# An attention kernel's hand-over between two phases: order of the last chunk, one step on another engine, extra small matmuls on TensorE

## The chip, the core and the metric

The kernel runs on one core of a Trainium2 chip. The metric is the device time of one execution in microseconds (us), the median of several runs. Engines are named as in the profile: PE (TensorE matmuls), PEld (its weight loads), DVE (VectorE), ACT (ScalarE), POOL (GpSimd), SP (SyncE, here only a DMA queue).

## What is computed

Input `x` is 4 x 1024 x 128 in f32. Three residual steps follow each other:

```python
x = x + 0.5 * ffn(layernorm(x), w_gate, w_up, w_down)
x = x + attention(layernorm(x), Wq, Wk, Wv, memory, memory_norm, memory_weight)
x = x + 0.5 * ffn(layernorm(x), w_gate, w_up, w_down)
# ffn: h = silu(x @ wg.T) * (x @ wu.T); h @ wd.T      (hidden width 384)
# attention, 16 query heads of width 8, 8 key and value heads:
scores = einsum('bsnd,btnd->bnst', q, k) / sqrt(8); a_dot = softmax(scores) @ v
sigma_q = elu(q); a_mem = (sigma_q @ memory) / (sigma_q @ memory_norm)
out = a_dot * (1 - w) + a_mem * w;  w = sigmoid(memory_weight)
```

## The kernel before

The work has three phases, and each engine has its own instruction stream; the streams meet at semaphores. What an engine does next is set by the order in which the code is written out, nothing is scheduled.

**Phase 1** (lines "phase1" on each engine) takes the 4096 rows of x in 8 chunks of 512. For each chunk it does the first feed-forward step (`ffn_up`, `ffn_tanh`, `ffn_hidden`, `ffn_down`, `ffn_residual`), the second layernorm (`proj_moments` on DVE, `proj_scale` on POOL, `proj_normalise` on ACT, `proj_transpose` on PE, `proj_xn` on ACT), the projections (`proj` on PE), the split of q and k into a rounded part and a residue (`proj_first` on ACT, `proj_residues` on DVE), elu(q) (`q_neg` = min(q,0), `q_exp` = exp(q_neg), `q_elu` = max(q_exp - 1, q)) and the memory read-out (`memory_product` on PE, `memory_read` on DVE). The steps of neighbouring chunks are interleaved. q and k go through DRAM to the layout that attention needs.

**Phase 2** runs over 32 pairs of batch and key head. A pair has two query heads (g = 0, 1) and 8 blocks of 128 queries. The softmax subtracts a row maximum, so for each block and head PE first makes a 128 x 1024 tile of scores in the PSUM tensor `wide[g]`, with two matmuls of 512 columns each (`max_scores`), and DVE reduces it to 128 maxima (`row_maxima`, one TENSOR_REDUCE). This is called a tile of maxima here. Its matmuls use 60 rows of the array: g = 0 the lower half, g = 1 the upper. The maxima become operand rows (`split_max` on POOL, `turn_max` on DVE, `m_to_operand` by DMA), so that the second pass of scores (`scores` on PE, 64 rows) comes with the maximum subtracted; ACT takes exp; `weigh_values` on PE multiplies with v (128 rows, 32 columns). The maxima run 5 blocks ahead of the scores. A `max_scores` tile waits until DVE has reduced the tile that held the same `wide[g]`.

**The hand-over** lies between them. The first pair needs all of its maxima before its first score, so 22 tiles of maxima stand ahead of the loop. They are numbered 1 to 22 here. PE makes tiles 1 and 2 inside the last step of phase 1 and the others by `first_scores` (a count of 4 is two tiles), between the last steps of the last chunk but one (`before`) and the last chunk (`last`): the memory product of `before`, then the transposes, the projections and the memory product of `last`. DVE has the same order with `first_maxima`. The chunk's q goes through PSUM tensor `read_b` (`q_b`), and `tr_b`, `y_b` are the banks 4 and 5. After tile 18 DVE turns the first pair's maxima (`turn_max(0)`); the loop's first scores wait for them (`m_in`). In the loop's first two rounds of the first pair (i = 0 and 1) four tiles of maxima are made per round instead of two, so tiles 23 to 30 belong to these rounds.

`stay_warm(n, out)` issues n matmuls of the identity with itself (128 rows, 128 columns, f32), whose results nobody reads. In the kernel before there is one such call, 18 of them at the very start.

Of the kernel before, what the change touches and what calls it, by code (L numbers as in the profile page):

```python
# [29 lines left out]
CHUNKS = B * S // CH  # L30
TILES = S // P
# [9 lines left out]
START = 3  # L41
# [15 lines left out]
def build(nc, x, wq, wk, wv, memory, memory_norm, memory_weight, wg_t, wu_t, wd_t, out):  # L57
# [10 lines left out]
    with ctx:  # L68
# [70 lines left out]
        t_b, pv_b = banks[4:7], banks[7]  # L139
# [40 lines left out]
        def at(n, c, k):  # L180
            return c * n + k
# [7 lines left out]
        def do(step, pair, h, k, *more):  # L189

            c = chunk(pair, h, k)
            if c is not None:
                step(*c, *more)
# [5 lines left out]
        def chunk_loop(eng, body):  # L199


            for pair in (-1, 0):
                body(pair, 0)
                body(pair, 1)
            with eng.Fori(1, CHUNKS // 2 - 1) as pair:
                body(pair, 0)
                body(pair, 1)
            body(CHUNKS // 2 - 1, 0)
            body(CHUNKS // 2 - 1, 1)
# [318 lines left out]
        def _(act):  # L528
# [43 lines left out]
            def proj_first(pair, h):  # L572

                act.wait_ge(spilled[h], at(32, pair, CREDIT))
                act.wait_ge(q_ps, at(2, pair, h + 1))
                act.activation(q_p[:, h, 0, :].bitcast(f32r), q_b[:, :], ACT.Copy).then_inc(q1_done, 1)
                act.wait_ge(k_ps, at(2, pair, h + 1))
                act.activation(k_p[:, h, 0, :].bitcast(f32r), k_b[:, 0:CH // 2], ACT.Copy).then_inc(k1_done, 1)
                act.wait_ge(v_ps, at(2, pair, h + 1))
                if isinstance(pair, int) and pair == 0 and h == 0:  # L580
                    act.wait_ge(ones_set, 1)
                for m in range(TPC):
                    o = (h * TPC + m) * VW
                    i = act.activation(v_all[:, bass.ds(pair * HEADS_KV, HEADS_KV), o:o + DH],
                                       tr_b[:, KV * m:KV * m + KV].rearrange("p (j d) -> p j d", d=DH), ACT.Copy)
                i.then_inc(v_sb, 1)

            def proj_second(pair, h):
                act.wait_ge(q_min, at(2, pair, h + 1))
                act.activation(q_exp[:, :], q_neg[:, :], ACT.Exp).then_inc(q_expd, 1)  # L590

            def phase1(pair, h):
                do(lambda *c: ffn_tanh(f1, *c, 1), pair, h, 0)
# [43 lines left out]
        def _(dve):  # L637
# [70 lines left out]
                moments(lambda m: x1_c[:, h, m, :], st6b, mvb[:, :, :], ln2, at(4, pair, 2 * h))  # L708

            def proj_residues(pair, h):  # L710
                dve.wait_ge(q1_done, at(2, pair, h + 1))
                dve.tensor_scalar(q_neg[:, :], q_b[:, :], 0.0, None, ALU.min).then_inc(q_min, 1)
                dve.tensor_tensor(q_p[:, h, 1, :].bitcast(f32r), q_b[:, :], q_p[:, h, 0, :], ALU.subtract
                                  ).then_inc(q2_done, 1)
                dve.wait_ge(k1_done, at(2, pair, h + 1))
                dve.tensor_tensor(k_p[:, h, 1, :].bitcast(f32r), k_b[:, 0:CH // 2], k_p[:, h, 0, :], ALU.subtract
                                  ).then_inc(k2_done, 1)
# [80 lines left out]
            def phase1(pair, h):  # L798
                do(proj_elu, pair, h, -2)
                do(lambda *c: ffn_hidden(f1, *c, 1), pair, h, 0)  # L800
                do(lambda *c: ffn_hidden(f1, *c, 2), pair, h, 0)
                do(memory_read, pair, h, -2)
                if isinstance(pair, int) and 2 * pair + h == CHUNKS - 1:
                    first_maxima(0, 2)
                if not (isinstance(pair, int) and pair < 0):
                    do(lambda *c: ffn_moments(f1, *c), pair, h, 2)
                do(lambda *c: ffn_hidden(f1, *c, 0), pair, h, 1)
                do(lambda *c: ffn_residual(f1, *c), pair, h, 0)
                do(proj_residues, pair, h, -1)
                do(proj_moments, pair, h, 0)  # L810


            chunk_loop(dve, phase1)
# [54 lines left out]
        def _(pe):  # L868
# [63 lines left out]
            def stay_warm(n, out, eye=ident):  # L932


                for _ in range(n):
                    mm(out[:, 0:P], eye[:, :], eye[:, :], start=True, stop=True)
# [15 lines left out]
                if half == 1:  # L952
                    i.then_inc(a_ready, 1)

            def first_scores(start, end):

                for n in range(start, end):
                    max_scores(0, 0, 0, n // (4 * TILES), n // 4 % TILES, n % 4)

            def phase1(pair, h):  # L960
                do(lambda *c: ffn_up(f1, *c, 1), pair, h, 0)
# [39 lines left out]
                    m.then_inc(pv_done, 1)  # L1001

            chunk_loop(pe, phase1)
            before, last = (CHUNKS // 2 - 1, 0), (CHUNKS // 2 - 1, 1)
            first_scores(4, 8)
            memory_product(*before)
            proj_transpose(*last)
            first_scores(8, 12)
            proj(*last)
            first_scores(12, 20)  # L1010
            memory_product(*last)
            first_scores(20, 4 * (TILES + 1))
            pe.wait_ge(am_done, CHUNKS)
            pe.wait_ge(v_sb, CHUNKS)
            first_scores(4 * (TILES + 1), 4 * (TILES + START))

            def pairs(it, first, last):
                for u in range(SLOTS):
                    J = it * SLOTS + u
                    for i in range(TILES):  # L1020
                        n, st = tiles_ahead(first, u, i)[0]
                        across = without_maxima(last, u, i)
                        for q in range(2 * GROUP):
                            scores(J, u, i, q, across)
                            if not across:
                                max_scores(it, u, J, n, st, q)
                            if q % 2 == 1:
                                if i == 1:
                                    for part in range(q // 2 * GROUP):
                                        weigh_values(J, u % 2, 0, part, without_maxima(last, u, 0))  # L1030
                                elif i > 1:
                                    weigh_values(J, u % 2, i - 1, q // 2, without_maxima(last, u, i - 1))
                                elif not (first and u == 0):
                                    weigh_values(J - 1, (u - 1) % 2, TILES - 1, q // 2,
                                                 u > 0 and without_maxima(last, u - 1, TILES - 1))
                        for n, st in tiles_ahead(first, u, i)[1:]:
                            for q in range(2 * GROUP):
                                max_scores(it, u, J, n, st, q)

                        if last and u == 2 and i == 5:  # L1040
                            pe.wait_ge(a_used, 2 * TILES * PAIRS)
                            ffn_transpose(f3, 0, 0, banks[2])
                        if last and u == 2 and i == 6:
                            ffn_up(f3, 0, 0, 0)
# [35 lines left out]
```

## Time and profile before

| what | us |
|---|---|
| median of 3 runs | 867.82 |
| the runs | 868.09, 867.82, 863.61 |
| the profiled execution's own time | 863.83 |
| its span, first to last instruction | 862.0 |

The profile is of one execution, nearer to the lowest of the three runs than to the two others. It has a busy time for each engine, the clock granted to PE in slices of the span, a chain of waits, and groups of instructions. PE is busy for 98% of the span and DVE for 89%; a busy PE is not one at its peak, since a matmul at half clock is busy twice as long. So the granted clock has to be read beside it: it is at full speed except between 111 and 153 us, in the hand-over.

### The profile page before, as it was taken

Reading aid. Unit: us, or ns where it says so; the run is one execution under the profiler, and the core shown is the slowest. Engines: PE = TensorE matmul, PEld = TensorE weight load, DVE = VectorE, ACT = ScalarE, POOL = GpSimd, SP = SyncE. Lnnn points to the kernel's source line nnn. Section 1 sums busy time; section 2 is a strip of 40 time slices with the busy share of each in tenths; the row PEclk is TensorE's granted clock in tenths of the full one; section 3 lists DMA queues with packets and bytes.
Section 4 is the critical chain, followed back from the end, with each engine's and each line's share of the span. In section 5 each row is a group of like instructions: output and inputs, shape, how many; then the busy total and the mean of one; then the engine's idle time right before and its main releaser. Section 6 shows DMA issues by size and latency. Waiting matters only on the chain.

```text
span 862.0 us, 18088 instructions
## 1 busy us (share of the span) xinstructions
PE 842.4 (98%) x7028; PEld 373.0 (43%) x7028; DVE 764.9 (89%) x972; ACT 644.4 (75%) x1247; POOL 246.6 (29%) x563
## 2 busy tenths in 40 slices
PE   7999979999999999999999999999999999999997
PEld 5566644333333333333333333333333333434655
DVE  5788789999999999999999999999999999932675
ACT  3665422788888888888888888888888888987442
POOL 7343320022233332222222222333222233323320
PEclk9999975999999999999999999999999999999999
DMA  3223221010100000000111000000000000000011
GB/s 109 75 89 127 90 100 35 13 35 31 31 27 27 27 28 28 28 28 27 29 34 36 31 31 28 28 27 28 28 27 28 27 30 26 2 3 2 25 37 37
DMA packets 32825, 32.28 MB, mean 37 GB/s; under 512 B 11432, under 2 KB 26600, under 8 KB 32744
## 3 DMA queue, kind: packets, MB, share of 16 engines
q1 hardware_dynamic: 32456, 30.78, 11.5%
q8 instruction: 54, 0.88, 0.4%
q10 hardware_dynamic: 288, 0.39, 0.2%
q14 instruction: 27, 0.22, 0.1%
HBM read 21.73 MB, written 8.39 MB: 35 GB/s over the span
## 4 chain that ended last, share of the span: by engine, by line
PE 94%; DVE 3%; ACT 1%; DMA 0%; POOL 0%; issue 0%; DVEq 0%; ACTq 0%
PE read_b L998 33%; PE bank L985 27%; PE read_b L985 12%; PE wide L887 5%; PE bank L900 5%; PE wide L888 5%; PE wide L950 4%; DVE m_neg L770 2%; PE read_b L914 1%; PE bank L920 1%; PE bank L876 1%; PE bank L907 1%; PE read_b L928 1%; DMA x_n<-x 0%; PE read_b L916 0%; ACT xn_hat L538 0%
## 5 line engine op out<-in xcount | busy, mean ns | idle before, releaser
L770 DVE TENSOR_REDUCE m_neg<-wide 128x1 f32<-128x1024 f32 x512 | 611.5, 1216 | 13.2 <-PE wide L950 12.0
L614 ACT ACTIVATE probs<-bank 128x512 f32<-128x512 f32 x704 | 398.8, 597 | 70.6 <-PE bank L985 30.6
L950 PE MATMUL wide<-k_op,q_op 60*128 60x512 f32 x1024 | 385.9, 460 | 5.4 <-DVE m_neg L770 5.4
L998 PE MATMUL read_b<-probs,v 128*32 128x256 f32 x4096 | 321.2, 391 | 0.1
L985 PE MATMUL bank<-q_op,k_op 64*128 64x512 f32 x704 | 292.8, 451 | 0.1
L614 ACT ACTIVATE probs<-read_b 128x512 f32<-128x512 f32 x320 | 190.4, 595 | 43.5 <-PE read_b L985 30.1
L985 PEld LDWEIGHTS bank<-q_op,k_op 64*128 64x128 f32 x704 | 120.6, 185 | 148.5 <-ACT probs L614 121.6
L950 PEld LDWEIGHTS wide<-k_op,q_op 60*128 60x128 f32 x1024 | 157.6, 189 | 25.1 <-DVE m_neg L770 22.3
L998 PEld LDWEIGHTS read_b<-probs,v 128*32 128x32 f32 x4096 | 84.2, 108 | 170.6 <-ACT probs L614 132.2
L985 PE MATMUL read_b<-q_op,k_op 64*128 64x512 f32 x320 | 143.5, 448 | 0.0
L469 POOL TENSOR_TENSOR r_sum<-o_s,neg 128x16 f32<-128x16 f32 x32 | 93.3, 2915 | 23.2 <-DVE o_s L796 23.2
L985 PEld LDWEIGHTS read_b<-q_op,k_op 64*128 64x128 f32 x320 | 59.4, 186 | 65.3 <-ACT probs L614 63.4
L461 POOL COPY v<-v_all 128x72 f32<-128x72 f32 x32 | 8.0, 250 | 255.9 <-PE read_b L998 255.9
L677 DVE SCALAR_TENSOR_TENSOR gated<-th,wide 128x512 f32<-128x512 f32 x48 | 32.6, 679 | 40.3 <-ACT th L566 40.0
L449 POOL CAST m_hi<-m_neg 128x16 bf16<-128x16 f32 x32 | 6.3, 197 | 194.1 <-DVE m_neg L770 194.1
L566 ACT ACTIVATE th<-wide 128x512 f32<-128x512 f32 x48 | 28.5, 594 | 40.7 <-PE wide L888 40.5
L887 PE MATMUL wide<-x_t,w_f 128*128 128x512 f32 x96 | 51.1, 614 | 2.8 <-ACT x_t L559 1.4
L888 PE MATMUL wide<-x_t,w_f 128*128 128x512 f32 x96 | 49.0, 592 | 0.0
L900 PEld LDWEIGHTS bank<-w_f,hid 128*128 128x128 f32 x384 | 44.8, 192 | 5.5 <-issue 5.5
L900 PE MATMUL bank<-w_f,hid 128*128 128x128 f32 x384 | 45.6, 275 | 0.5 <-DVE hid L680 0.5
L680 DVE TENSOR_TENSOR hid<-gated,wide 128x512 f32<-128x512 f32 x48 | 33.0, 687 | 1.7
L796 DVE STREAM_TRANSPOSE o_s<-read_b 128x512 f32<-128x512 f32 x32 | 22.6, 706 | 8.5 <-PE read_b L998 8.5
(90 smaller groups left out, 426.3 us busy)
## 6 DMA issues: line engine op xcount, KB each, us to landing
q_op<-q_spill SPq DMA_DIRECT2D x64, 128.0 KB
k_op<-k_spill SPq DMA_DIRECT2D x128, 64.0 KB
q_spill<-q_p SPq DMA_DIRECT2D x8, 512.0 KB
q_op<-m_rows SPq DMA_DIRECT2D x248, 4.0 KB
x_n<-x SPq DMA_DIRECT2D x8, 256.0 KB, 2.9
x_r<-x SPq DMA_DIRECT2D x8, 256.0 KB, 3.5
k_spill<-k_p SPq DMA_DIRECT2D x8, 256.0 KB
out<-out_c SPq DMA_DIRECT2D x8, 256.0 KB, 2.3
```

Of the source, the lines that this page charges most:

```text
L469: pool.tensor_tensor(r_sum[:, :, :], o_s[:, par, :, :, DH], neg_16[:, :, :], ALU.pow).then_inc(o_norm, 1)
L566: act.activation(th[:, n % 2, :], gate_b[n % 2][:, :], ACT.Tanh, scale=TANH_SCALE).then_inc(f.th, 1)
L614: act.activation(probs[:, i % 2, g, 4 * half:4 * half + 4, :].rearrange("p t s -> p (t s)"), t_b[(4 * i + q) % 3][:, :], ACT.Exp, scale=SM ...
L677: dve.scalar_tensor_tensor(gated[:, n % 2, :], th[:, n % 2, :], 1.0, gate_b[n % 2][:, :], ALU.add, ALU.mult).then_inc(f.gated, 1)
L680: dve.tensor_tensor(hid[:, h, k, :], gated[:, n % 2, :], up_b[n % 2][:, :], ALU.mult).then_inc(f.hidden, 1)
L770: dve.tensor_reduce(m_neg[:, par, g, st:st + 1], wide[g][:, :], AX.X, ALU.max, negate=True).then_inc(a_used, 1)
L887: mm(gate_b[n % 2][:, :], w_f[:, 0, P * k:P * k + P], x_t[:, h, :], start=True, stop=True)
L888: mm(up_b[n % 2][:, :], w_f[:, 1, P * k:P * k + P], x_t[:, h, :], start=True, stop=True).then_inc(f.gu, 1)
L900: i = mm(y_b[:, P * m:P * m + P], hid[:, h, k, P * m:P * m + P], w_f[:, 2, P * k:P * k + P], start=(m == 0 and k == 0), stop=(m == TPC - 1 ...
L950: i = mm(wide[g][:, 512 * half:512 * half + 512], q_op[rows, slot, P * st:P * st + P], k_op[rows, slot, 512 * half:512 * half + 512], star ...
L985: mm(t_b[idx % 3][:, :], k_op[rows, u, P * i:P * i + P], q_op[rows, u, 512 * half:512 * half + 512], start=True, stop=True).then_inc(t_rea ...
L998: m = mm(pv_b[VPAD * b:VPAD * b + VPAD, CH // 2 * g:CH // 2 * g + CH // 2], v9[:, par, i, :], probs[:, i % 2, g, :, SQ * b:SQ * b + SQ], s ...
```

## The change

Three edits, all of them written into the instruction streams by hand.

1. On DVE, in the last chunk's step alone, `proj_moments` of the last chunk stands ahead of `proj_residues` of the chunk before it.
2. In every chunk `q_neg` is made by ACT (Relu of -q, so the exp gets scale -1), behind the rounded part of q; DVE only waits for it (`q_min`).
3. On PE one `stay_warm` matmul stands behind each tile of maxima from tile 3 to tile 22, three more ahead of the memory product of `before`, two more ahead of the last projections, and one behind each of the second tiles of round i = 0 in the loop (two in all). PE waits once for the last residual before it writes to `y_b`. And the last chunk's transposes stand behind tiles 5 and 6; before they stood ahead of them.

```diff
@@ ACT, proj_first / proj_second
                 act.activation(q_p[:, h, 0, :].bitcast(f32r), q_b[:, :], ACT.Copy).then_inc(q1_done, 1)
+                act.activation(q_neg[:, :], q_b[:, :], ACT.Relu, scale=-1.0).then_inc(q_min, 1)
...
-                act.activation(q_exp[:, :], q_neg[:, :], ACT.Exp).then_inc(q_expd, 1)
+                act.activation(q_exp[:, :], q_neg[:, :], ACT.Exp, scale=-1.0).then_inc(q_expd, 1)
@@ DVE, proj_residues
-                dve.wait_ge(q1_done, at(2, pair, h + 1))
-                dve.tensor_scalar(q_neg[:, :], q_b[:, :], 0.0, None, ALU.min).then_inc(q_min, 1)
+                dve.wait_ge(q_min, at(2, pair, h + 1))
@@ DVE, phase1
-                do(proj_residues, pair, h, -1)
-                do(proj_moments, pair, h, 0)
+                if isinstance(pair, int) and 2 * pair + h == CHUNKS - 1:
+                    proj_moments(pair, h)
+                    proj_residues(pair, h - 1)
+                else:
+                    do(proj_residues, pair, h, -1)
+                    do(proj_moments, pair, h, 0)
@@ PE, first_scores
-            def first_scores(start, end):
+            def first_scores(start, end, warm=0):
                 for n in range(start, end):
                     max_scores(0, 0, 0, n // (4 * TILES), n // 4 % TILES, n % 4)
+                    if n % 2 == 1:
+                        stay_warm(warm, y_b)
@@ PE, between the phases
+            pe.wait_ge(f1.res, CHUNKS)
-            first_scores(4, 8)
+            first_scores(4, 8, 1)
+            stay_warm(3, y_b)
             memory_product(*before)
+            first_scores(8, 12, 1)
             proj_transpose(*last)
-            first_scores(8, 12)
+            stay_warm(2, y_b)
             proj(*last)
-            first_scores(12, 20)
+            first_scores(12, 20, 1)
             memory_product(*last)
-            first_scores(20, 4 * (TILES + 1))
+            first_scores(20, 4 * (TILES + 1), 1)
...
-            first_scores(4 * (TILES + 1), 4 * (TILES + START))
+            first_scores(4 * (TILES + 1), 4 * (TILES + START), 1)
@@ PE, pairs
                                 max_scores(it, u, J, n, st, q)
+                                if i == 0 and q % 2 == 1:
+                                    stay_warm(1, pv_b)
```

PE from the last chunk's projections on, in the kernel before (4 matmuls of L950 are two tiles):

```order
L920 MATMUL bank<-wv_s,xn_t 128x64 x4
L950 MATMUL wide<-k_op,q_op 128x512 x4
L928 MATMUL read_b<-mem_s,q_elu 128x130 x4
L907 MATMUL bank<-ident,xn_hat 128x128 x4
L950 MATMUL wide<-k_op,q_op 128x512 x4
L914 MATMUL read_b<-xn_t,wq_s 128x512
```

The same place in the changed kernel (L954 are the maxima, L940 the extra matmuls, L911 the transposes):

```order
L924 MATMUL bank<-wv_s,xn_t 128x64 x4
L954 MATMUL wide<-k_op,q_op 128x512 x2
L940 MATMUL bank<-ident 128x128
L954 MATMUL wide<-k_op,q_op 128x512 x2
L940 MATMUL bank<-ident 128x128 x4
L932 MATMUL read_b<-mem_s,q_elu 128x130 x4
L954 MATMUL wide<-k_op,q_op 128x512 x2
L940 MATMUL bank<-ident 128x128
L954 MATMUL wide<-k_op,q_op 128x512 x2
L940 MATMUL bank<-ident 128x128
L911 MATMUL bank<-ident,xn_hat 128x128 x4
L940 MATMUL bank<-ident 128x128 x2
```

The two tiles of a block no longer follow each other directly, and the transposes have moved behind tiles 5 and 6.

DVE at the end of phase 1, in the kernel before (x_c is the last residual, st6b and mvb the last chunk's moments, L770 the maxima of tiles 3 and 4):

```order
L690 SCALAR_TENSOR_TENSOR x_c<-bank,x_r 128x512
L712 TENSOR_SCALAR q_neg<-read_b 128x512
L713 TENSOR_TENSOR q_p<-read_b,q_p 128x512
L716 TENSOR_TENSOR k_p<-read_b,k_p 128x256
L641 BN_STATS st6b<-x_c 128x6 x4
L645 BN_AGGR mvb<-st6b 128x2 x4
L722 SCALAR_TENSOR_TENSOR q_elu<-q_exp,read_b 128x512
```

And in the changed kernel:

```order
L691 SCALAR_TENSOR_TENSOR x_c<-bank,x_r 128x512
L642 BN_STATS st6b<-x_c 128x6 x4
L646 BN_AGGR mvb<-st6b 128x2 x4
L713 TENSOR_TENSOR q_p<-read_b,q_p 128x512
L716 TENSOR_TENSOR k_p<-read_b,k_p 128x256
L722 SCALAR_TENSOR_TENSOR q_elu<-q_exp,read_b 128x512
```

The moments have moved up by three instructions and `q_neg` is gone from DVE.

## Rows read from the trace of the kernel before

**Rows 1.** Windows: busy us per engine, then granted clock (1.00 full, 0.50 half); steady loop.
```profile
200.00:240.00 40.00, 40.00 (x384) 15.39 (x384) 39.48 (x37) 34.43 (x65) 10.81 (x25) 1.00 0.10 30
```

**Rows 2.** Windows, same columns (length, PE, PEld, DVE, ACT, POOL, clock): the hand-over.
```profile
108.20:111.60 3.40, 1.61 (x12) 1.11 (x12) 3.31 (x13) 1.42 (x7) 0.39 (x2) 1.00 0.47 163
111.60:115.05 3.45, 2.48 (x10) 2.18 (x11) 3.36 (x6) 1.65 (x4) 1.24 (x2) 0.51 0.28 110
...
121.90:125.25 3.35, 2.48 (x13) 1.56 (x13) 3.35 (x5) 0.00 (x0) 0.00 (x0) 1.00 0.53 190
125.30:128.70 3.40, 2.38 (x6) 1.03 (x5) 3.33 (x6) 0.00 (x0) 1.21 (x3) 0.50 0.13 49
...
139.00:149.20 10.20, 9.63 (x24) 5.23 (x24) 9.49 (x9) 3.88 (x8) 0.00 (x0) 0.50 0.17 55
149.20:152.60 3.40, 3.40 (x22) 1.43 (x21) 1.61 (x3) 0.55 (x2) 0.00 (x0) 0.50 0.00 0
```

**Rows 3.** Timeline (start, us, engine, line), ACT in a chunk of phase 1.
```profile
72.03 0.58 ACT L584 ACTIVATE v_all<-bank 128x64 f32 x4 [0.76 <-PE bank L920]
```

**Rows 4.** Timeline: the end of phase 1 on DVE.
```profile
106.70 0.69 DVE L690 SCALAR_TENSOR_TENSOR x_c<-bank,x_r 128x512 f32<-128x512 f32 x1 [0.53 <-PE bank L900]
108.25 0.69 DVE L712 TENSOR_SCALAR q_neg<-read_b 128x512 f32<-128x512 f32 x1 [0.86 <-ACT q_p L576]
109.79 0.86 DVE L641 BATCH_NORM_STATS2 st6b<-x_c 128x6 f32<-128x128 f32 x4
110.98 0.65 DVE L722 SCALAR_TENSOR_TENSOR q_elu<-q_exp,read_b 128x512 f32<-128x512 f32 x1
```

**Rows 5.** Timeline, same stretch, ACT.
```profile
109.61 0.65 ACT L590 ACTIVATE q_exp<-q_neg 128x512 f32<-128x512 f32 x1
112.97 1.65 ACT L538 ACTIVATE xn_hat<-x_c,rstdb 128x128 f32<-128x128 f32 x4 [2.71 <-POOL rstdb L417]
```

**Rows 6.** Timeline, PE in the hand-over: tiles 3 and 4, memory product, transposes, tiles 5 and 6, q.
```profile
109.07 0.74 PE L950 MATMUL wide<-k_op,q_op 60*128 60x512 f32 x4
111.69 2.10 PE L928 MATMUL read_b<-mem_s,q_elu 128*128 128x130 f32 x8 [1.88 <-DVE q_elu L722]
114.67 1.11 PE L907 MATMUL bank<-ident,xn_hat 128*128 128x128 f32 x4 [0.88 <-ACT xn_hat L538]
115.72 1.23 PE L950 MATMUL wide<-k_op,q_op 60*128 60x512 f32 x4
116.87 1.90 PE L914 MATMUL read_b<-xn_t,wq_s 128*128 128x512 f32 x2
```

**Rows 7.** Timeline, DVE: maxima of tiles 5 and 6, and of 11 and 12.
```profile
116.97 2.36 DVE L770 TENSOR_REDUCE m_neg<-wide 128x1 f32<-128x1024 f32 x2 [1.94 <-PE wide L950]
127.33 2.35 DVE L770 TENSOR_REDUCE m_neg<-wide 128x1 f32<-128x1024 f32 x2
```

**Rows 8.** Timeline, PE ahead of the clock's second fall.
```profile
122.37 0.73 PE L950 MATMUL wide<-k_op,q_op 60*128 60x512 f32 x2 [1.31 <-DVE m_neg L770]
123.50 0.73 PE L950 MATMUL wide<-k_op,q_op 60*128 60x512 f32 x2 [0.40 <-DVE m_neg L770]
124.16 1.16 PE L928 MATMUL read_b<-mem_s,q_elu 128*128 128x130 f32 x8
```

**Rows 9.** Timeline: tiles of maxima at half clock, PE and DVE.
```profile
128.60 2.35 PE L950 MATMUL wide<-k_op,q_op 60*128 60x512 f32 x4 [1.02 <-DVE m_neg L770]
129.85 2.36 DVE L770 TENSOR_REDUCE m_neg<-wide 128x1 f32<-128x1024 f32 x2 [0.18 <-PE wide L950]
132.39 2.36 DVE L770 TENSOR_REDUCE m_neg<-wide 128x1 f32<-128x1024 f32 x2 [0.17 <-PE wide L950]
```

**Rows 10.** Timeline: turning of the maxima, end of the double rounds on DVE and PE.
```profile
137.26 0.96 DVE L783 STREAM_TRANSPOSE m_first<-m_parts 32x64 f32<-32x64 f32 x4
152.39 7.00 DVE L770 TENSOR_REDUCE m_neg<-wide 128x1 f32<-128x1024 f32 x6 [1.79 <-PE wide L950]
153.66 0.49 PE L950 MATMUL wide<-k_op,q_op 60*128 60x512 f32 x1 [0.91 <-DVE m_neg L770]
```

## The prediction, as put on record

> **What bounds the kernel now.** I read three views in this order: the windows (which engine is full, and at which granted clock), the timeline of the hand-over, and in it the waits in brackets.
>
> In the steady loop PE is busy for 40.00 of 40.00 us at full clock, DVE for 39.48 and ACT for 34.43 [rows 1]. None of the three edits is in that loop. So nothing is to be had there, and what counts is the moment at which it gets going. I take as that moment 153.66 us, where PE starts the first tile of a single round [rows 10]; the reader should see behind it six maxima without a gap, 7.00 us for 6, so 1.167 us each.
>
> Ahead of that lies the hand-over, where DVE is nearly always busy and PE's clock is at half in two stretches [rows 2]. DVE has 28 tiles to reduce there besides the chunk's steps. What it loses is visible as idle time in front of an instruction: 0.86 us ahead of q_neg [rows 4], 1.94 us ahead of tiles 5 and 6 [rows 7], 0.17 to 0.18 us ahead of each later pair of tiles [rows 9], 1.79 us ahead of tile 29 or 30 [rows 10].
>
> **Edit 2 in the steady chunks of phase 1: nothing.** ACT makes the rounded q, then the rounded k, then waits 0.76 us for the values [rows 3]. A Relu is not in the trace; the nearest row is the exp of the same size, 0.65 us [rows 5], and it fits into that gap. DVE starts the q residue when q_neg is there, whoever made it; one pass on either engine is 0.65 or 0.69 us [rows 4, 5]. If the cover were gone, the cost would be up to 0.1 us in each of 8 chunks. I take 0, with 0 to +0.8 in the range.
>
> **Edit 1, the last chunk's moments first.** They can start at the end of the residual, 106.70 + 0.61 = 107.31 instead of 109.79 us [rows 4]: 2.48 us sooner. xn_hat waited for POOL behind them until 112.97 [rows 5], so it now starts at 110.5 and ends at 112.1. q_elu waits for q_exp, which ends at 109.61 + 0.65 = 110.26 as before, so it starts at 110.3 instead of 110.98 [rows 4, 5]: 0.7 us sooner, and with it the maxima of tiles 3 and 4, which end at 110.9 + 2 x 1.167 = 113.2.
>
> But PE can't use the early xn_hat. Its transposes now stand behind tile 6, and tile 6 waits for the maxima of tile 4 at 113.2. Two tiles of one block ran side by side in the two halves of the array: 4 matmuls in 0.74 us [rows 6], no longer than the 2 of one tile, 0.73 us [rows 8]. A matmul over the whole array between them ends that. From 113.3: tile 6 until 113.95, or, since the tiles are now one behind the other, 114.6; the extra matmul until about 115.0; so the transposes start at about 115.0, not at 114.67 [rows 6]. What PE does gain is the clock: the q projection takes 1.0 instead of 1.90 us, if the clock is full. It would start at 116.1 instead of 116.87, so q is ready at 117.2, 1.7 us sooner, and from there on everything on DVE is 1.7 us sooner. (q_neg on ACT and on DVE cost the same on that path.) Bounds: -1.0 if PE needs some 0.7 us more for its turns between half and whole array, -2.5 if it gets the whole lead of the moments. **Term A: -1.7 us.**
>
> **Edit 3 if the clock stays up.** DVE takes from the maxima of tile 11 at 127.33 to the turning at 137.26 [rows 7, 10] 9.93 us for 8 tiles, which are worth 8 x 1.167 = 9.34 us: -0.6. From the turning to the last maxima that PE waits for at 153.66 are 16.40 us [rows 10]; without a gap they are 0.95 for the turning, 11 tiles x 1.167 = 12.84, and 0.1 until PE starts, so 13.9: -2.5. The extra matmul costs nothing then: a tile takes PE 0.65 us, the extra one 0.2 to 0.4, together less than DVE's 1.167. **Term B: -3.1 us, if the clock stays up.** With term A this is -4.8 us.
>
> **Does it stay up?** I don't think so. The rows show what PE did before it fell to 1.2 GHz at 125.3 us, and how it stood before at 2.4 GHz. Between 121.90 and 125.25 [rows 2] it ran two tiles of maxima and a memory product of four whole-array matmuls of 130 columns [rows 8]. In the changed kernel the same time holds three tiles and three extra matmuls of 128 columns: one tile of half-array work more, and one whole-array matmul less. Half-array and whole-array work taken together, that is no more than what stood before the fall. And half-array matmuls do little for the clock: from 139.00 to 149.20 PE was busy for 9.63 of 10.20 us with 60- and 64-row matmuls and stayed at half [rows 2]; the clock came back at 152.6, after 3.40 us that were mostly the 128-row products with v. Around the turning, where DVE does no maxima for 0.95 us, there is even less.
>
> The Trainium skill ("TensorE: Matmul & The Clock Gate", section "Why this matters for your kernels") says that the clock is kept by avoiding long idle gaps of PE between bursts. The trace does not agree: the clock fell at 125.3 though the longest wait ahead of it was 1.31 us [rows 8]. By that rule the changed kernel, whose gaps are shorter still, stays at full clock; this is the first rival below.
>
> **Edit 3 at half clock.** Before, a pair of tiles took 2.54 us (129.85 to 132.39 [rows 9]), 1.27 per tile: DVE's 1.167 nearly covered PE. With the extra matmul it doesn't. From two tiles' start to a whole-array matmul behind them are 116.87 - 115.72 = 1.15 us at half clock [rows 6], and an extra one, two records, is worth 2 x 2.10 / 8 = 0.5 us by the memory product's 8 records, 0.43 without its tail. So a tile costs PE at least 1.58 us; 1.28 if the turns between half and whole array were free (1.15 less its 0.3 of turning, plus 0.43), about 1.85 if the turn back costs as much again. I take 1.58, since 1.15 is measured at such a turn. From tile 11 to tile 26 these are 16 tiles x (1.58 - 1.27) = +5.0 us. The 0.95 us of the turning is now covered, since PE goes on meanwhile: -1.0. **Term C: +4.0 us.** With A: +2.3. Ends: 16 x 0.01 - 1.0 - 1.7 = -2.5, and 16 x 0.58 - 1.0 - 1.7 = +6.6.
>
> **Sum.** Against the profiled execution, 863.83 + 2.3 = 866.1 us. That execution is 4.0 us under the median of the runs, of which two are at 868; I put the sum on the median: 867.82 + 2.3 = **870.1 us**. I call within 0.5% (863.5 to 872.2 us) no change, about what a measurement of this kernel can tell.
>
> **The rivals.**
> *The clock stays up.* For it: PE's gaps shrink to 0.1 to 0.5 us, and the extra work is over all 128 rows. Against: the comparison with rows 8. It gives A + B = -4.8 us: 863.0 on the median. Chance 0.22; half of this is faster by over 0.5%.
> *The clock falls, but the extra matmuls are nearly free.* PE turns between half and whole array without loss. Then A and the covered turning are left, -2.5 to -1.0 us: 865.3 to 866.8. Chance 0.13.
> *Slower: the clock falls and each turn is paid twice.* At 1.85 us per tile PE becomes the bound for all tiles from 11 to 26: +6.6 us, 874.4. It decides where a tile with its extra matmul takes more than about 1.75 us (16 x 0.48 = 7.7, less 2.7, is +5.0). Chance 0.17. If the clock falls already before the last projections, q takes 1.90 us again and term A goes too.
> *Edit 1 brings nothing*, since the transposes wait for tile 6 anyway. This is partly in the sum; in full it adds 1.0 us to any case.
>
> **How the numbers follow.** The likeliest, falls at 1.58 us a tile, has 0.48 and its own range 867 to 872.5. The range of 8 in 10 leaves out the far ends of the first and of the third rival: 862 to 874.5. Faster by over 0.5%: half of the first rival, and a little for low runs, 0.2. Slower by over 0.5%: the third rival, and of the likeliest the part above 872.2 us, 0.3. Same: 0.5.
>
> **What would show it.** In the changed profile: the clock in the windows from 120 to 150 us (half: the likeliest; full: the first rival); the spacing of the maxima on DVE while it is half (1.27 before, 1.6 predicted, 1.167 if the clock is full); the idle time ahead of the maxima of tiles 5 to 8; the start of the transposes (115.0, not 112.5); the start of the moments at 107.3; the chunks of phase 1 at the same distance as before, which speaks for edit 2 at nothing. The moment of 153.66 us should move by +2.3. I am wrong if what PE did ahead of the fall at 125.3 us is no guide to what it does at this clock with the extra matmuls, or if a turn costs far less at half clock than 0.3 us.

## The result, and the profile after

| | us, median (lowest to highest, executions) |
|---|---|
| kernel before, on the same chip | 864.82 (863.42 to 868.09, 20) |
| changed kernel | 867.71 (866.25 to 871.40, 20) |
| ratio | 1.0034, 95% interval 1.0019 to 1.0050 |

So the change costs 2.9 us, within the 0.5% that I had called no change; 870.1 us was forecast. The profiled executions lie further apart, 863.83 against 870.97 us (+7.14), because both kernels' executions spread and the profile caught a low one of the kernel before and a high one of the changed kernel. Of the changed kernel the lowest executions, 866.3 us, have a mean granted clock of 0.986, the highest, 871.4 us, of 0.977, and the profiled one, with 0.978, is one of the seven highest of 20. The reader should keep this in mind: the rows below are of an execution in which TensorE was at half clock longer than in most.

The windows of the changed kernel (length; busy us on PE, PEld, DVE, ACT, POOL; granted clock; DMA share; GB/s), to be held against [rows 2]:

```profile
112.00:115.40 3.40, 3.40 (x22) 2.43 (x21) 3.33 (x7) 0.23 (x1) 1.01 (x3) 1.00 0.13 54
115.40:118.80 3.40, 3.16 (x20) 1.76 (x18) 1.54 (x3) 1.96 (x4) 0.68 (x2) 1.00 0.15 57
118.80:122.20 3.40, 3.40 (x14) 1.95 (x14) 3.32 (x5) 1.08 (x5) 0.00 (x0) 1.00 0.13 48
122.25:125.65 3.40, 3.40 (x13) 2.51 (x13) 2.61 (x4) 0.00 (x0) 0.00 (x0) 0.50 0.50 183
125.65:141.00 15.35, 15.35 (x33) 8.26 (x34) 10.74 (x12) 0.00 (x0) 3.19 (x12) 0.50 0.07 24
141.00:156.35 15.35, 15.05 (x40) 7.76 (x38) 11.29 (x14) 3.38 (x7) 0.00 (x0) 0.50 0.12 36
156.35:159.75 3.40, 3.40 (x23) 1.43 (x21) 1.72 (x3) 0.77 (x2) 0.00 (x0) 0.50 0.00 0
```

The kernel before was at half clock in two stretches, with full clock between them. The first one, which reached into the last projections, is gone. The second one came sooner and lasts longer, 122.2 to 159.8 us, and in it PE has no gap but one of 0.30 us, while DVE, once nearly full, works only 10.74 of 15.35 us. DVE and PE have changed places.

The timeline of the changed kernel, DVE (start, us, instruction, and in brackets the idle time ahead of it):

```profile
107.38 0.87 DVE L642 BATCH_NORM_STATS2 st6b<-x_c 128x6 f32<-128x128 f32 x4
...
110.25 0.69 DVE L722 SCALAR_TENSOR_TENSOR q_elu<-q_exp,read_b 128x512 f32<-128x512 f32 x1 [0.54 <-ACT q_exp L591]
...
118.43 0.69 DVE L713 TENSOR_TENSOR q_p<-read_b,q_p 128x512 fp32r<-128x512 f32 x1 [1.86 <-ACT q_neg L577]
...
119.53 2.36 DVE L770 TENSOR_REDUCE m_neg<-wide 128x1 f32<-128x1024 f32 x2
...
125.53 0.21 DVE L728 RECIPROCAL r_den<-read_b 128x8 f32<-128x8 f32 x1 [0.79 <-PE read_b L932]
...
126.68 1.22 DVE L770 TENSOR_REDUCE m_neg<-wide 128x1 f32<-128x1024 f32 x1
128.55 1.23 DVE L770 TENSOR_REDUCE m_neg<-wide 128x1 f32<-128x1024 f32 x1 [0.65 <-PE wide L954]
130.43 1.23 DVE L770 TENSOR_REDUCE m_neg<-wide 128x1 f32<-128x1024 f32 x1 [0.65 <-PE wide L954]
...
140.93 0.97 DVE L783 STREAM_TRANSPOSE m_first<-m_parts 32x64 f32<-32x64 f32 x4
141.84 1.17 DVE L770 TENSOR_REDUCE m_neg<-wide 128x1 f32<-128x1024 f32 x1
```

A wait of 0.65 us stands ahead of each of the seven tiles behind tile 11, where before 0.17 or 0.18 stood ahead of a pair [rows 9]. PE, the same execution:

```profile
114.81 0.60 PE L911 MATMUL bank<-ident,xn_hat 128*128 128x128 f32 x4
...
116.09 1.12 PE L918 MATMUL read_b<-xn_t,wq_s 128*128 128x512 f32 x2 [0.24 <-ACT xn_t L570]
...
125.42 1.22 PE L954 MATMUL wide<-k_op,q_op 60*128 60x512 f32 x2
126.57 0.79 PE L940 MATMUL bank<-ident 128*128 128x128 f32 x2
127.30 1.22 PE L954 MATMUL wide<-k_op,q_op 60*128 60x512 f32 x2
...
160.82 0.49 PE L954 MATMUL wide<-k_op,q_op 60*128 60x512 f32 x1 [0.90 <-DVE m_neg L770]
```

A tile begins every 1.88 us (125.42, 127.30): 1.15 us until the extra matmul, 0.73 us from that to the next tile. The moment at which the single rounds begin was 153.66 [rows 10] and is 160.82, +7.16, which is the whole difference of the profiled executions. It splits at two moments: tile 11 begins 0.65 us sooner (126.68 against 127.33 [rows 7]); from there to the turning it takes 14.25 instead of 9.93 us (+4.32); from the turning to the single rounds 19.89 instead of 16.40 us (+3.49).

### The profile page after: what moved, and what is told of

It reads as the page before. It is cut to its first block, busy times and chain, and to the rows that moved or that the text cites. A ratio compares the mean times of both kernels' runs of the same rounds, so it can differ in the third digit from the quotient of the medians.

```text
span 869.2 us, 18197 instructions
## 1 busy us (share of the span) xinstructions
PE 856.5 (99%) x7082; PEld 382.9 (44%) x7082; DVE 760.9 (88%) x964; ACT 647.9 (75%) x1255; POOL 247.0 (28%) x563
## 4 chain that ended last, share of the span: by engine, by line
PE 97%; DVE 1%; ACT 1%; DMA 0%; issue 0%; POOL 0%; DVEq 0%
PE read_b L1004 33%; PE bank L991 27%; PE read_b L991 12%; PE wide L891 5%; PE bank L904 5%; PE wide L954 5%; PE wide L892 5%; PE bank L940 1%; PE bank L924 1%; PE read_b L918 1%; PE read_b L932 1%; PE bank L880 1%; PE read_b L920 1%; PE bank L911 1%; DMA x_n<-x 0%; DVE m_neg L770 0%
## 5 line engine op out<-in xcount | busy, mean ns | idle before, releaser
L770 DVE TENSOR_REDUCE m_neg<-wide 128x1 f32<-128x1024 f32 x512 | 612.0, 1216 | 18.5 <-PE wide L954 17.2
L954 PE MATMUL wide<-k_op,q_op 60*128 60x512 f32 x1024 | 388.8, 460 | 1.2 <-DVE m_neg L770 1.2
L954 PEld LDWEIGHTS wide<-k_op,q_op 60*128 60x128 f32 x1024 | 158.4, 189 | 14.0 <-DVE m_neg L770 10.1
L538 ACT ACTIVATE x_hat<-x_n,rstd 128x128 f32<-128x128 f32 x60 | 25.4, 489 | 6.4 <-POOL rstd L417 6.4
```

The lines of the kernel that those rows point to most:

```text
L770: dve.tensor_reduce(m_neg[:, par, g, st:st + 1], wide[g][:, :], AX.X, ALU.max, negate=True).then_inc(a_used, 1)
L954: i = mm(wide[g][:, 512 * half:512 * half + 512], q_op[rows, slot, P * st:P * st + P], k_op[rows, slot, 512 * half:512 * half + 512], star ...
```

## The experiments

Each median is compared with runs of the kernel before on the same chip. The questions in turn: does the loss come from edit 3, and within it from what: the transposes moved behind tile 6, the turns between half and whole array, or the low clock? And is edit 1's gain real?

**Edits 1 and 2 without edit 3.** The changed kernel with PE's order and matmuls as before:

```diff
-            first_scores(8, 12, 1)
             proj_transpose(*last)
-            stay_warm(2, y_b)
+            first_scores(8, 12)
...
-            first_scores(12, 20, 1)
+            first_scores(12, 20)
...
```

> Edits 1 and 2 alone: the last chunk's moments first and q_neg on ACT, with PE's order and matmuls as in the kernel before (no extra matmuls, transposes ahead of tiles 5 and 6). Theory (the changed kernel loses by its extra matmuls at half clock, and its transposes behind tile 6 throw away the lead of the moments): the transposes start at 112.2 to 112.5 us instead of 114.7, the clock still goes to half in the hand-over with about 1.27 us per tile, and the time is 2 to 4 us under the kernel before, ratio 0.995 to 0.998. Rival (q_neg on ACT lengthens the way to the residues and to the maxima behind them, or slows the chunks of phase 1): ratio 1.000 to 1.003.

Measured: 862.66 us (12 executions) against 865.14, ratio 0.9967 (0.9951 to 0.9983). PE, then DVE, in its timeline:

```profile
112.48 1.06 PE L911 MATMUL bank<-ident,xn_hat 128*128 128x128 f32 x4
...
114.62 1.23 PE L918 MATMUL read_b<-xn_t,wq_s 128*128 128x512 f32 x2
```

```profile
124.40 2.34 DVE L770 TENSOR_REDUCE m_neg<-wide 128x1 f32<-128x1024 f32 x2
126.93 2.35 DVE L770 TENSOR_REDUCE m_neg<-wide 128x1 f32<-128x1024 f32 x2 [0.18 <-PE wide L954]
```

The transposes now use the early moments (112.48 instead of 114.67 [rows 6]), tile 11 comes 2.93 us sooner than before, and the waits of 0.18 us per pair are back although the clock is at half (0.50 in the windows from 122 to 148 us). So edits 1 and 2 gain, and edit 3 takes that and more.

**Edit 3 alone.** DVE's order and `q_neg` as before, PE as in the changed kernel:

```diff
-                if isinstance(pair, int) and 2 * pair + h == CHUNKS - 1:
-                    proj_moments(pair, h)
-                    proj_residues(pair, h - 1)
-                else:
-                    do(proj_residues, pair, h, -1)
-                    do(proj_moments, pair, h, 0)
+                do(proj_residues, pair, h, -1)
+                do(proj_moments, pair, h, 0)
...
```

> Edit 3 alone: the extra matmuls and the transposes behind tile 6, with DVE and ACT as in the kernel before. Theory: edits 1 and 2 bring nothing once the transposes stand behind tile 6, so this is as slow as the changed kernel, ratio 1.002 to 1.005 to the kernel before, with 1.87 us from tile to tile at half clock. Rival (edits 1 and 2 do bring the 1.7 us of term A in the changed kernel): 1.7 us slower than the changed kernel, ratio 1.0055 or more.

Measured: 867.14 us (12) against 865.14, ratio 1.0018 (1.0003 to 1.0033). DVE in its timeline:

```profile
131.38 1.22 DVE L770 TENSOR_REDUCE m_neg<-wide 128x1 f32<-128x1024 f32 x1 [0.65 <-PE wide L950]
133.25 1.23 DVE L770 TENSOR_REDUCE m_neg<-wide 128x1 f32<-128x1024 f32 x1 [0.65 <-PE wide L950]
```

The same 0.65 us. Beside edit 3, the two others bring nothing that shows: 1.0018 without them, 1.0034 with them, intervals that overlap. Their lead is lost at the transposes: the maxima of tile 7 begin at 119.62 us here and at 119.53 with all three edits. None of these 12 executions is above 868.9 us, seven of 20 with all three edits are at 870 or more; whether edits 1 and 2 make the clock fall sooner there, these few executions don't show.

**The changed kernel without its extra matmuls**, the transposes still behind tile 6:

```diff
-            first_scores(8, 12, 1)
+            first_scores(8, 12)
             proj_transpose(*last)
-            stay_warm(2, y_b)
...
-                                if i == 0 and q % 2 == 1:
-                                    stay_warm(1, pv_b)
```

> The changed kernel without any of its extra matmuls; the transposes stay behind tiles 5 and 6, edits 1 and 2 stay. Theory: the pitch of the tiles at half clock goes back from 1.87 to 1.27 us, and the time falls to that of the kernel before or 1 us under it, ratio 0.998 to 1.001. Rival (the loss is from the order of the transposes, the extra matmuls only fill idle time of PE): ratio stays at 1.002 to 1.005.

Measured: 866.57 us (12) against 865.14, ratio 1.0007 (0.9992 to 1.0023); mean clocks 0.970 to 0.978, lower than with the extras. PE, then DVE:

```profile
115.36 1.75 PE L918 MATMUL read_b<-xn_t,wq_s 128*128 128x512 f32 x2 [0.69 <-ACT xn_t L570]
```

```profile
127.23 2.35 DVE L770 TENSOR_REDUCE m_neg<-wide 128x1 f32<-128x1024 f32 x2
129.77 2.36 DVE L770 TENSOR_REDUCE m_neg<-wide 128x1 f32<-128x1024 f32 x2 [0.18 <-PE wide L954]
```

Without extras a pair takes 2.54 us again at half clock. Two things follow. The extras make the 1.88 us. And with the transposes behind tile 6 the kernel is 3.9 us slower by the medians (862.66 against 866.57). In the profiled execution the clock falls under the projections, and q takes 1.75 us from 115.36 instead of 1.23 us from 114.62.

**The same extras on half the rows.** Each `stay_warm` behind a tile uses 64 rows of the identity instead of 128, so that PE needn't leave its halves; number, columns and places as in the changed kernel (`spare` is `y_b`, for the last four tiles ahead of the loop `pv_b`; the three and two ahead of the memory product and the projections stay whole):

```diff
-                    mm(out[:, 0:P], eye[:, :], eye[:, :], start=True, stop=True)
+                    mm(out[:, 0:P], eye[rows, :], eye[rows, :], start=True, stop=True)
...
-                        stay_warm(warm, y_b)
+                        stay_warm(warm, spare, rows=slice(0, HALF))
```

> The changed kernel with its extra matmuls on 64 rows of the array (the lower half) instead of 128; the same number and columns (the identity's lower half with itself, results unread as before). Theory (the extra matmul costs its own 0.43 us at half clock plus 0.3 us for the turns between half and whole array): without turns the pitch at half clock falls from 1.87 to 1.3 to 1.6 us, and the time is within 2 us of the kernel before. Rival (the cost is that of any instruction pair in PE's order, turns have no part): pitch stays 1.8 to 1.9 us and the ratio 1.002 to 1.005. In both the clock falls to half in the hand-over.

Measured: 861.37 us (6) against 865.14, ratio 0.9949 (0.9931 to 0.9966). The windows, then DVE and PE in the timeline:

```profile
126.10:149.90 23.80, 22.04 (x85) 14.04 (x85) 20.67 (x22) 4.46 (x8) 2.01 (x10) 0.50 0.11 38
```

```profile
127.29 2.36 DVE L770 TENSOR_REDUCE m_neg<-wide 128x1 f32<-128x1024 f32 x2 [0.18 <-PE wide L954]
129.82 2.36 DVE L770 TENSOR_REDUCE m_neg<-wide 128x1 f32<-128x1024 f32 x2 [0.17 <-PE wide L954]
```

```profile
128.57 1.22 PE L954 MATMUL wide<-k_op,q_op 60*128 60x512 f32 x2 [0.18 <-DVE m_neg L770]
129.59 0.41 PE L940 MATMUL bank<-ident 64*128 64x128 f32 x1
129.70 0.79 PE L954 MATMUL wide<-k_op,q_op 60*128 60x512 f32 x1
129.80 0.84 PE L940 MATMUL bank<-ident 64*128 64x128 f32 x3
```

This is the run that settles where the loss comes from. The clock is at half for 23.8 us, an extra stands behind every tile, and a pair takes 2.53 us as if it weren't there: it runs beside the other half's tile, which begins (129.70) before the extra has ended. So neither the number of extras nor the low clock costs the time, but that they take the whole array: then nothing can run beside them, and PE turns to the whole array and back. The run takes both away at once and can't tell the extra's own work from the turns. The rows give an estimate of the shares in the 1.88 us. The step from one to two whole-array extras, further down, adds 1.30 - 1.07 = 0.23 us at full clock, so about 0.46 at half; of the 0.73 us from the extra to the next tile some 0.27 are left for the turn back; and the extra on the same half begins 1.02 us after its tile (128.57 to 129.59), the whole-array one 1.15. So own work and the two turns weigh about the same, 0.46 against 0.40 us. By the ratios 0.85% lie between this kernel and the changed one; between executions of the same mean clock, 0.986, it is 5 us (861.1 to 861.4 against 866.3 to 866.5). A whole-array extra behind every second tile only, which would leave the others free to run side by side, wasn't tried. Of the expectation the time was off: I had looked for no gain on the kernel before, but here the clock stayed up until 126.0 us, past the last projections and their memory product, and edit 1's lead came through.

**The transposes ahead of tiles 5 and 6 as well**, extras on half the rows:

```diff
-            first_scores(8, 12, 1)
             proj_transpose(*last)
+            first_scores(8, 12, 1)
```

> The changed kernel with its extra matmuls on 64 rows (as in e4) and, besides, the last chunk's transposes ahead of tiles 5 and 6, as in the kernel before. Theory: PE starts the transposes at 112.2 to 112.5 us instead of 113.7, the idle time of 1.02 us ahead of the last residues on DVE goes, and the time is up to 1 us under that of e4: ratio 0.993 to 0.995 to the kernel before. Rival (the place of the transposes doesn't matter, since q has slack against the maxima of tiles 5 and 6): as e4, 0.995.

Measured: 861.35 us (9) against 864.99, ratio 0.9957 (0.9940 to 0.9973). The transposes began at 112.46 instead of 113.74 us and the time is the same as without this edit. With the projections at full clock in both kernels, the transposes' place is worth nothing that can be seen. So the 3.9 us above seem to belong to the clock more than to the place; that is argued from the two pairs of runs, not shown by one of its own.

**The same with wider extras.** From tile 7 on, extras on the lower half with 384 columns (two of them behind tiles 12 and 20), 256 or 384 in the first two rounds of the loop:

```diff
+            def fill(n, cols, out):
+                for _ in range(n):
+                    mm(out[:, 0:cols], ident[0:HALF, :], x_t[0:HALF, 1, 0:cols], start=True, stop=True)
...
-                        stay_warm(warm, y_b)
+                        fill({11: 2, 19: 2}.get(n // 2, 1), 128 if n // 2 < 6 else 384, spare)
```

> As e5, but with far more extra work on the lower half of the array: from tile 7 on 384 columns (f32, the identity with old feed-forward input, results unread) behind each tile, two of them behind tiles 12 and 20, and more in the first two rounds of the loop. They run beside the tiles of the upper half. Theory: the clock stays full through the hand-over, DVE takes its maxima every 1.167 us without a gap, the time is 2 us under that of e5, ratio 0.990 to 0.993. Rival (the clock falls all the same, half-array work does not hold it): at half clock the lower half is the bound with more than 1.6 us per tile, ratio 1.002 or more.

Measured: 857.17 us (9) against 864.99, ratio 0.9941 (0.9905 to 0.9977). Six executions at 857.0 to 857.2 with a mean clock of 0.999 or 1.000, three at 866.5 to 866.7 with 0.984. So where the clock is held the gain is 7.8 us, but at this width it isn't always held.

**Edit 1 alone and edit 2 alone**, each on the kernel before; the first as in the diff of the change:

```diff
+                if isinstance(pair, int) and 2 * pair + h == CHUNKS - 1:
+                    proj_moments(pair, h)
+                    proj_residues(pair, h - 1)
```

> Edit 1 alone (the last chunk's moments first), all else as in the kernel before. Theory: it carries nearly all of what edits 1 and 2 gave together (ratio 0.9967), so 0.996 to 0.998. Rival (the two share the gain, since q_neg on DVE costs 0.6 us twice in DVE's row of the hand-over): 0.998 to 0.999.

```diff
+                act.activation(q_neg[:, :], q_b[:, :], ACT.Relu, scale=-1.0).then_inc(q_min, 1)
...
-                dve.tensor_scalar(q_neg[:, :], q_b[:, :], 0.0, None, ALU.min).then_inc(q_min, 1)
```

> Edit 2 alone (q_neg made by ACT), all else as in the kernel before. Theory: nothing, 0.999 to 1.001, and the chunks of phase 1 stand at the same distance as before. Rival (it takes 0.6 us twice out of DVE's row): 0.998 to 0.999. Rival (ACT's longer row delays x_hat or the residues in phase 1): 1.001 or more.

Measured against 864.99 us: edit 1 alone 860.83 (7), ratio 0.9952 (0.9934 to 0.9969); edit 2 alone 865.67 (12), ratio 1.0005 (0.9988 to 1.0021). Edit 1 carries the gain, some more than I had expected; edit 2 is worth nothing.

**Clock kept, more firmly.** The wide extras with 448 columns (384 behind tiles 14, 16, 18 and 22), 320 or 448 in the loop's first rounds:

```diff
-                        fill({11: 2, 19: 2}.get(n // 2, 1), 128 if n // 2 < 6 else 384, spare)
+                        fill({11: 2, 19: 2}.get(n // 2, 1), 128 if n // 2 < 6 else 384 if n // 2 in (13, 15, 17, 21) else 448, spare)
```

> As e6, with somewhat more extra work on the lower half: 448 columns behind most tiles from 7 on (384 behind the tiles 14, 16, 18 and 22), 320 and 448 in the loop's first two rounds. In e6 6 of 9 runs were at 857.1 us and 3 at 866.6. Theory: those 3 are runs in which the clock still fell; with more work it stays up in more of them, so nearly all runs are at 857 to 858 us and the ratio is 0.990 to 0.992. Rival (the 3 high runs have another cause, or the added work makes the lower half the bound even at full clock): the same share of runs at 866 us, or all of them 1 us or more above 857.

Measured: 857.17 us (6, all within 0.3 us) against 865.59, ratio 0.9897 (0.9875 to 0.9919). The cores view, and DVE's timeline:

```profile
core 0: 855.5 us, clock 1.000
```

```profile
124.36 9.13 DVE L770 TENSOR_REDUCE m_neg<-wide 128x1 f32<-128x1024 f32 x8
133.41 0.96 DVE L783 STREAM_TRANSPOSE m_first<-m_parts 32x64 f32<-32x64 f32 x4
134.30 11.35 DVE L770 TENSOR_REDUCE m_neg<-wide 128x1 f32<-128x1024 f32 x10
145.87 7.00 DVE L770 TENSOR_REDUCE m_neg<-wide 128x1 f32<-128x1024 f32 x6 [0.22 <-PE wide L959]
```

PE at the first single round:

```profile
147.15 0.49 PE L959 MATMUL wide<-k_op,q_op 60*128 60x512 f32 x1 [0.48 <-DVE m_neg L770]
```

From tile 11 to the last of the double rounds DVE has one wait, 0.22 us. The row that began at 152.39 [rows 10] begins at 145.87, 6.52 us sooner. This is the best version found: it beats the kernel before by 8.4 us, and by the ratios the changed one by 1.4%.

**Two whole-array extras behind each tile instead of one:**

```diff
-            first_scores(8, 12, 1)
+            first_scores(8, 12, 2)
...
-                                    stay_warm(1, pv_b)
+                                    stay_warm(2, pv_b)
```

> The changed kernel with two whole-array extra matmuls behind each tile where it has one. A tile with two takes PE 1.3 us at full clock against DVE's 1.167, and 2.3 us at half clock. Theory (the extras cost what they take of PE's row, and at one per tile they were too few to hold the clock): the clock stays full or nearly so, tiles come every 1.3 us, and the time is under the changed kernel's, ratio to the kernel before 0.996 to 1.000. Rival (whole-array extras do not hold the clock at any number, they only cost): 2.3 us per tile at half clock, 6 to 8 us more than the changed kernel, ratio 1.010 or more.

Measured: 861.03 us (7) against 865.59, ratio 0.9943 (0.9923 to 0.9963). The windows, and PE in the timeline:

```profile
120.00:130.00 10.00, 10.00 (x51) 6.60 (x51) 9.72 (x13) 0.92 (x5) 1.89 (x5) 1.00 0.26 94
130.00:147.00 17.00, 16.55 (x79) 10.04 (x78) 16.58 (x18) 2.27 (x5) 1.30 (x7) 1.00 0.12 40
```

```profile
125.83 0.73 PE L954 MATMUL wide<-k_op,q_op 60*128 60x512 f32 x2
126.49 0.71 PE L940 MATMUL bank<-ident 128*128 128x128 f32 x4
127.13 0.73 PE L954 MATMUL wide<-k_op,q_op 60*128 60x512 f32 x2
```

Twice the extra work, and by the ratios 0.9% faster than with one. The clock is full throughout and a tile with both extras and both turns takes 1.30 us, near DVE's 1.167. By the ratios one whole-array extra was the worst number of the three tried: 0 gives 1.0007 (0.9992 to 1.0023), 1 gives 1.0034 (1.0019 to 1.0050), 2 give 0.9943. That two are better than either is clear; the intervals of 0 and 1 still overlap by a little.

## Why the prediction was right, and where it was off

The measured time lies near the forecast, and the clock fell and the extras cost time, as forecast. But in the profiled execution a tile took 1.88 us, past the 1.75 at which I had said that the third rival decides, and two terms were off: term A gave -0.65 us for -1.7, and term C +7.81 for +4.0. So the mechanism was right, and the number owes something to luck.

**Edit 2: 0, right.** Alone it is 1.0005, and the last chunk's residual starts at 106.66 against 106.70 us [rows 4] after seven chunks. Whether it costs something beside edit 1 stays open: edits 1 and 2 together gave 0.9967, edit 1 alone 0.9952, from executions that fall into the same two clusters (near 861 and near 864.1 us), six and six of them with both edits, six and one with edit 1 alone. The intervals overlap.

**Edit 1 and the transposes (term A, -1.7): right as far as tile 8, then partly lost.** The steps were forecast at 107.3 (moments), 110.3 (q_elu), 115.0 (transposes), 116.1 (q projection), 117.2 (q ready); the rows show 107.38, 110.25, 114.81, 116.09 and 117.2 (116.09 + 1.12). The residues then wait 1.86 us for it: the lead of 2.4 us had nowhere to go, as forecast. The maxima of tiles 7 and 8 begin at 119.53; in the trace of before, DVE has for them

```profile
121.09 2.36 DVE L770 TENSOR_REDUCE m_neg<-wide 128x1 f32<-128x1024 f32 x2
```

which makes -1.56. At tile 11 it is -0.65. The step I left out: the memory product of the last chunk lies between, and it ran behind the clock's fall, so DVE waited 0.79 us for it.

**"Does it stay up? I don't think so": right.** In none of the 20 executions did the clock stay up; the highest mean is 0.986, which is 2 x 0.014 x 864.4 = 24 us at half. It fell at 122.2 us in the profiled one, behind 3.40 us in which PE was busy for all of 3.40. That also decides between the forecast from rows 8 and the rule of the Trainium skill ("TensorE: Matmul & The Clock Gate", section "Why this matters for your kernels"), that avoiding long idle gaps of PE keeps the clock. Here there was no gap, and the clock fell. The first rival is out for this kernel. Where other versions kept the clock, term B held: in the run with 448 columns DVE takes 9.05 us from tile 11 to the turning (124.36 to 133.41) and 13.74 from there to the single rounds (147.15), -3.5 us in all where the term has -3.1. With two whole-array extras the medians are 4.6 us apart (865.59 - 861.03), near the -4.8 of terms A and B, but that is chance: the profiled executions are 2.76 us apart (863.83, 861.07), since tile 11 comes only 0.27 us sooner (127.06) and the tiles every 1.30 us. One ground of this part was wrong: that half-array matmuls do little for the clock. In the row named they didn't bring it back; but in the run with 448 columns nothing else was added from tile 7 on, and the mean clock was 0.999 or 1.000 in six of six executions.

**Term C (+4.0): the mechanism right, the size too small.** The term took 1.58 us a tile and named 1.85 us as the case in which the turn back costs as much again. Measured: 1.88. The rows show both turns: 1.15 us from a tile's start to the extra, as much as two tiles side by side took in rows 6, and 0.73 us from the extra, whose own work I had put at 0.43 to 0.5, to the next tile. Up to the turning, with its seven waits of 0.65 us, that gave +4.32 us, where the term has 8 x 0.31 = 2.5, and +3.49 behind it where it has 8 x 0.31 - 1.0 = 1.5. The turning itself was covered as forecast: the tile behind it starts at 141.84 without a wait. The term counted 16 tiles with an extra, but tiles 23 and 24 have none behind them, and PE made 14 such tiles at half clock (11 to 22, 25 and 26). So the third rival's mechanism is what happened, PE as the bound at 1.85 us or more per tile, and in this execution in its size too: +7.16 us on the moment 153.66, against its +6.6 and the +2.3 of the sum.

**Why the median still came out near the sum.** The length of the half-clock stretch differs between executions. A mean clock of 0.978 on 869.2 us is 38 us at half, one of 0.986 on 864.4 us is 24 us. These 14 us are worth 870.97 - 866.28 = 4.7 us, 0.34 us for each, and a tile that takes 1.88 us where DVE needs 1.167 loses 0.38 of its time. So the price per tile about explains the spread as well. I had reckoned with one moment of the fall, that of before; by the median execution, with less time at half clock than the profiled one, the shift is +2.9 us, close to the +2.3 of a sum that was too small per tile and too large in tiles. That agreement is partly luck. When the clock falls in other executions of the changed kernel wasn't profiled. The nearest is the kernel with edit 3 alone, at 867.82 us and a mean clock of 0.984 like the middle executions of the changed one: it was at half from 128.2 to 155.5 us, made 11 tiles with an extra in that time, and began its single rounds at 157.55, +3.9 us. About 1 us of that is gone by the medians because the median of the kernel before, 864.82, lies that much above its profiled execution.

**The base.** 870.1 stands on a median of 867.82 from three runs; 20 runs give 864.82. Forecast and result differ by 2.4 us: 3.0 too much for the base, 0.6 too little for the shift.

**"Edit 1 brings nothing"** is right inside the changed kernel (1.0018 against 1.0034) and wrong for the edit itself, which alone gives -4.2 us, the largest part of any of the three.

## What to carry to other kernels

Work that is there only to keep TensorE's clock has to be costed at half clock, with the turns between partial and whole array that it forces, for the case that it doesn't hold the clock; too little of it can be worse than enough and no better than none (1.0034 with one whole-array extra, 0.9943 with two, 1.0007 without). Keep it to one half of the array where its neighbours use one half, so that it runs beside them, and raise it until the clock is full in every execution and not only in the profiled one. When two edits come together, look whether one moves the consumer of what the other makes early: here the transposes were put behind a tile of maxima, so the early moments had to wait for it.

## What the runs showed of the hardware

A whole-array matmul between half-array ones is dear at half clock. An extra matmul of 128 columns on 128 rows adds 1.88 - 1.27 = 0.61 us per tile at 1.2 GHz, with its own work and the turns to the whole array and back; the same on 64 rows adds nothing (2.53 us a pair). At 2.4 GHz a tile and one extra take 1.07 us, 0.65 for the tile and 0.42 from the extra's start to the next tile's, still below DVE's 1.167:

```profile
112.75 0.73 PE L954 MATMUL wide<-k_op,q_op 60*128 60x512 f32 x2
113.40 0.49 PE L940 MATMUL bank<-ident 128*128 128x128 f32 x2
113.82 0.73 PE L954 MATMUL wide<-k_op,q_op 60*128 60x512 f32 x2
```

The Trainium skill ("TensorEngine Tiling (Array Packing)", section "Key Properties") says that changing the tiling mode drains TensorE. The traces fit this, though they don't show the drain itself: at half clock about 0.13 us more passed before the extra on the whole array than before the one on the tile's own half (1.15 against 1.02), and about 0.27 behind it beyond its own work, by the estimate above.

I had not expected that a busy PE can lose its clock (3.40 of 3.40 us busy ahead of 122.2), nor that half-array extras beside the tiles could hold it. With 384 columns it fell in three of nine executions, with 448 in none of six; that the width made the difference isn't shown by so few.
